# One product that spreads the maxima, output chunks per feature chunk, and fewer, wider accumulating transfers in an adaptive-layer FFN kernel

### What is the reference?

```python
def cond(x, ada_emb, base_layer, w1, b1, w2, b2, ln_g, ln_b):        # x (8, 1024, 512)
    h = gelu(layernorm(ada_emb, ln_g, ln_b) @ w1 + b1, approximate=False)
    x_a, x_b = split(h @ w2 + b2, 2, axis=-1)                        # each (8, 512, 8)
    layer = base_layer[None] + einsum('bdr,bkr->bdk', x_a, x_b)
    return x + einsum('btc,bco->bto', x, layer)

def quant_fp8(v):                                                    # one scale for the whole tensor
    scale = min(448 / max(max(abs(v)), 1e-12), 448)
    return clip(v * scale, -448, 448).astype(float8_e4m3fn), 1 / scale

def ffn(y, weight, bias):                                            # weight (512, 512)
    w8, w_scale = quant_fp8(weight)
    y8, y_scale = quant_fp8(y)
    return ((y8 @ w8.T) * (y_scale * w_scale) + bias).astype(bfloat16)

out = x + ffn(cond(x, cond_1024, ...), weight, bias)
```

### What was edited?

- The maxima of the 128 partitions are spread to all partitions by one product (the column of maxima, broadcast, against the identity), and one reduction gives the maximum on every partition. Before, one product made a row, a reduction one number, and a second product spread it. A column of 1e-12 in `tile_max` replaces the clamp.
- Half of tile 0's first chunk is scaled on VectorE, beside ScalarE.
- In tile 0 each feature chunk is multiplied into all four output chunks before the next one, where before the output chunks 2 and 3 came after all feature chunks of 0 and 1.
- An accumulating DMA carries two chunks: 9 transfers for 18 chunks, where 20 transfers carried 20.
- 14 chunks are added on VectorE, where it was 12: chunks 2 and 3 of tile 3 are new, with their x loaded after the last layer product. Their stores go in pairs, but for tile 7.
- From tile 2 on the three rounding passes run over a whole tile each, where it was two halves each, and the order of the scaling and the additions among them differs.
- Short bursts of products without use (`keep_clock`) also run before the spreading product.

```diff
@@ -20,7 +20,8 @@
 STACKS = B // PER_STACK
 LN_EPS = 1e-5
 FP8_MAX = 448.0
-BY_DMA = {0: (0, 1), 1: (0, 1, 2, 3), 2: (0, 1, 2, 3), 3: (0, 1, 2, 3), 4: (0, 1, 2, 3), 5: (0, 1)}
+BY_DMA = {0: (0, 1), 1: (0, 1, 2, 3), 2: (0, 1, 2, 3), 3: (0, 1), 4: (0, 1, 2, 3), 5: (0, 1)}
+ON_DVE = ((0, 2), (0, 3), (3, 2), (3, 3), (5, 2), (5, 3), (6, 0), (6, 1), (6, 2), (6, 3), (7, 0), (7, 1), (7, 2), (7, 3))
 BANKS = (0, 4, 2, 6)
 
 
...
@@ -252,13 +247,18 @@
 
         def resid(t, j):
 
-            return {0: y[:, LAST, j, :], B - 3: resid_two[:, j % 2, :], B - 2: resid_four[:, j, :],
-                    B - 1: resid_last[:, j, :]}[t]
+            if t == 0:
+                return y[:, LAST, j, :]
+            home, first = {3: (resid_low, 2), 5: (resid_two, 2), 6: (resid_four, 0), 7: (resid_last, 0)}[t]
+            return home[:, j - first, :]
+
+        def ffn_pair(t, j):
+
+            home = scaled[:, j // 2, :] if t == 0 else y[:, t - 1, j // 2, :]
+            return home.bitcast(bf16).rearrange("p (j n) -> p j n", j=2)
 
         def ffn(t, j):
-
-            home = scaled[:, j // 2, :] if t == 0 else y[:, t - 1, j // 2, :]
-            return home[:, T // 2 * (j % 2):T // 2 * (j % 2 + 1)].bitcast(bf16)
+            return ffn_pair(t, j)[:, j % 2, :]
 
         block = ctx.enter_context(nc.Block())
 
@@ -311,25 +311,34 @@
 
 
             sp.wait_ge(layer_lo_ready, 2 * LAST + 2)
-            sp.dma_start(resid_two[:, :, :], x[B - 4, :, 2:4, :]).then_inc(resid_in[B - 3], 16)
-            sp.dma_start(resid_four[:, :, :], x[B - 3]).then_inc(resid_in[B - 2], 16)
+            sp.dma_start(resid_two[:, :, :], x[4, :, 2:4, :]).then_inc(resid_in[5], 16)
+            sp.dma_start(resid_four[:, :, :], x[5]).then_inc(resid_in[6], 16)
 
             sp.wait_ge(y_mm, 4 * LAST + 2)
-            sp.dma_start(resid_last[:, :, :], x[B - 2]).then_inc(resid_in[B - 1], 16)
+            sp.dma_start(resid_last[:, :, :], x[6]).then_inc(resid_in[7], 16)
+
+            sp.wait_ge(y_mm, 4 * B)
+            sp.dma_start(resid_low[:, :, :], x[2, :, 2:4, :]).then_inc(resid_in[3], 16)
 
             stores = 0
-            for t in (0, B - 3, B - 2, B - 1):
-                for j in range(KC):
-                    if j in BY_DMA.get(t, ()):
-                        continue
-                    parts = [slice(N * h, N * (h + 1)) for h in range(HALVES)] if t == LAST and j == KC - 1 \
-                        else [slice(0, T)]
-                    for cols in parts:
+            for n, (t, j) in enumerate(ON_DVE):
+                b = t - 1 if t else LAST
+                if t < LAST:
+
+                    if j % 2:
+                        sp.wait_ge(added, n + 1)
+                        both = {0: y[:, LAST, 2:4, :], 3: resid_low[:, :, :], 5: resid_two[:, :, :],
+                                6: resid_four[:, j - 1:j + 1, :]}[t]
+                        sp.dma_start(out[b, :, j - 1:j + 1, :], both).then_inc(stored, 16)
                         stores += 1
-                        sp.wait_ge(added, stores)
-                        sp.dma_start(out[t - 1 if t else LAST, :, j, cols], resid(t, j)[:, cols]).then_inc(stored, 16)
-
-            sp.wait_ge(added_by_dma, 16 * sum(len(chunks) for chunks in BY_DMA.values()))
+                else:
+                    parts = [slice(N * h, N * (h + 1)) for h in range(HALVES)] if j == KC - 1 else [slice(0, T)]
+                    for h, cols in enumerate(parts):
+                        sp.wait_ge(added, n + 1 + h)
+                        sp.dma_start(out[b, :, j, cols], resid(t, j)[:, cols]).then_inc(stored, 16)
+                        stores += 1
+
+            sp.wait_ge(added_by_dma, 16 * sum(len(chunks) // 2 for chunks in BY_DMA.values()))
             sp.wait_ge(stored, 16 * stores)
 
 
...
@@ -382,10 +391,10 @@
 
             pool.wait_ge(copied, 16 * len(BY_DMA))
             for t, chunks in BY_DMA.items():
-                for j in chunks:
-
-                    pool.wait_ge(ffn_ready, KC * t + j + 1)
-                    pool.dma_start(out[t - 1 if t else LAST, :, j, :], ffn(t, j), accum_op=ALU.add)\
+                for j in chunks[::2]:
+
+                    pool.wait_ge(ffn_ready, KC * t + j + 2)
+                    pool.dma_start(out[t - 1 if t else LAST, :, j:j + 2, :], ffn_pair(t, j), accum_op=ALU.add)\
                         .then_inc(added_by_dma, 16)
 
 
@@ -554,8 +563,10 @@
 
                     act.wait_ge(q_rounded, c - 1)
                 act.activation(scaled[:, c % 2, 0:N], head[:, :] if c == 0 else ps[:, 4 + c, :], ACT.Copy,
-                               scale=y_scale).then_inc(y_scaled, 1)
-                act.activation(scaled[:, c % 2, N:T], ps[:, c, :], ACT.Copy, scale=y_scale).then_inc(y_scaled, 1)
+                               scale=y_scale).then_inc(y_scaled, 2 if c == 0 else 1)
+                if c:
+                    act.activation(scaled[:, c % 2, N:T], ps[:, c, :], ACT.Copy, scale=y_scale)\
+                        .then_inc(y_scaled, 1)
             for h in range(2):
                 scale_y(1, h)
             act.wait_ge(unscale_ready, 1)
...
@@ -821,47 +832,45 @@
 
 
             dve.wait_ge(y_maxed, 4 * B + 1)
+            dve.wait_ge(least_max_there, 1)
             dve.tensor_reduce(part_max[:, :], tile_max[:, :], AX.X, ALU.max).then_inc(part_max_ready, 1)
 
-            dve.wait_ge(max_row, 1)
-            dve.tensor_reduce(all_max[:, :], ps_row, AX.X, ALU.max).then_inc(all_max_ready, 1)
-
-            dve.wait_ge(max_bcast, 1)
-            dve.tensor_scalar(sc[:, 4:5], ps_bcast, 1e-12, None, ALU.max).then_inc(max_steps, 1)
+            dve.wait_ge(maxima_spread, 1)
+            dve.tensor_reduce(sc[:, 4:5], ps_maxima, AX.X, ALU.max).then_inc(max_steps, 1)
             dve.wait_ge(max_steps, 1)
             dve.reciprocal(sc[:, 5:6], sc[:, 4:5]).then_inc(max_steps, 1)
             dve.wait_ge(max_steps, 2)
             dve.tensor_scalar(y_scale, sc[:, 5:6], FP8_MAX, FP8_MAX, ALU.mult, ALU.min).then_inc(scale_ready, 1)
             dve.wait_ge(scale_ready, 1)
+            dve.tensor_scalar(scaled[:, 0, N:T], ps[:, 0, :], y_scale, None, ALU.mult).then_inc(first_chunk_scaled, 1)
             dve.reciprocal(sc[:, 7:8], y_scale).then_inc(max_steps, 1)
-            dve.wait_ge(max_steps, 3)
-            dve.tensor_scalar(unscale, sc[:, 7:8], w_unscale, None, ALU.mult).then_inc(unscale_ready, 1)
-
 
             def scale_y(t, h):
                 dve.tensor_scalar(y[:, t - 1, 2 * h:2 * h + 2, :], y[:, t - 1, 2 * h:2 * h + 2, :], y_scale, None,
                                   ALU.mult).then_inc(y_scaled_dve, 1)
 
-            def round_up(t, h, par):
+            def round_up(t, par, h=None):
+
                 if t >= 2:
 
                     dve.wait_ge(ffn_mm, 4 * t - 4)
-                if t >= 2 and h == 1:
                     dve.wait_ge(y_scaled_dve, t - 1)
-                else:
-                    dve.wait_ge(y_scaled, 2 * KC + (h + 1 if t == 1 else t + 1))
-                dve.tensor_scalar(q_half(par, h).bitcast(i16), high_half(y[:, t - 1, 2 * h:2 * h + 2, :]), HALF_STEP,
-                                  None, ALU.add).then_inc(q_rounded, 2)
-
-            def cut(t, h, par):
-                dve.wait_ge(q_rounded, KC * t + 2 * h + 2)
-                dve.tensor_scalar(q_half(par, h).bitcast(i16), q_half(par, h).bitcast(i16), KEEP_MASK, None,
-                                  ALU.bitwise_and).then_inc(q_cut, 2)
-
-            def small_steps(t, h, par):
-                dve.wait_ge(q_cut, KC * t + 2 * h + 2)
-                dve.tensor_scalar(q_half(par, h), q_half(par, h), TO_SMALLEST_STEP, TO_SMALLEST_STEP,
-                                  ALU.add, ALU.subtract).then_inc(q_ready, 2)
+                dve.wait_ge(y_scaled, 2 * KC + (h + 1 if t == 1 else t + 1))
+                at = slice(0, KC) if h is None else slice(2 * h, 2 * h + 2)
+                dve.tensor_scalar(y_q[par][:, at, :].bitcast(i16), high_half(y[:, t - 1, at, :]), HALF_STEP,
+                                  None, ALU.add).then_inc(q_rounded, KC if h is None else 2)
+
+            def cut(t, par, h=None):
+                dve.wait_ge(q_rounded, KC * t + (KC if h is None else 2 * h + 2))
+                at = slice(0, KC) if h is None else slice(2 * h, 2 * h + 2)
+                dve.tensor_scalar(y_q[par][:, at, :].bitcast(i16), y_q[par][:, at, :].bitcast(i16), KEEP_MASK, None,
+                                  ALU.bitwise_and).then_inc(q_cut, KC if h is None else 2)
+
+            def small_steps(t, par, h=None):
+                dve.wait_ge(q_cut, KC * t + (KC if h is None else 2 * h + 2))
+                at = slice(0, KC) if h is None else slice(2 * h, 2 * h + 2)
+                dve.tensor_scalar(y_q[par][:, at, :], y_q[par][:, at, :], TO_SMALLEST_STEP, TO_SMALLEST_STEP,
+                                  ALU.add, ALU.subtract).then_inc(q_ready, KC if h is None else 2)
 
             def add_x(t, j):
 
@@ -876,21 +885,29 @@
             def second(t, par):
```

(87 more changed lines are left out.)

### What did one profiled run look like?

The page is one execution under the profiler, slowest core; times in us unless marked ns, Lnnn a source line. Parts: engine busy times, 40 slices in busy tenths (PEclk is TensorE's granted clock), DMA queues, the critical chain, the costliest instruction groups (busy, mean ns, idle before and its releaser), DMA issues.

```text
span 303.0 us, 3414 instructions
## 1 busy us (share of the span) xinstructions
PE 281.6 (93%) x1318; PEld 193.2 (64%) x1318; DVE 200.7 (66%) x213; ACT 137.9 (46%) x130; POOL 34.6 (11%) x43
## 2 busy tenths in 40 slices
PE   7999996989999999999999999999996999999940
PEld 2767532457888888888888888888882344444410
DVE  4872023188689596597197197196926999998970
ACT  3343002164325427425425425424005999999640
POOL 1270000000000000000000000000000067764000
PEclk9999999899999999999999999999999999999995
DMA  7999999992299000799880000003950079999997
GB/s 244 390 408 409 410 409 398 403 423 118 77 445 426 26 1 0 290 405 407 286 276 3 0 0 0 0 0 107 365 221 0 3 144 228 293 300 278 286 402 286
DMA packets 14459, 69.42 MB, mean 229 GB/s; under 512 B 1632, under 2 KB 1632, under 8 KB 12528
## 3 DMA queue, kind: packets, MB, share of 16 engines
q1 hardware_dynamic: 10976, 58.74, 50.5%
q0 software_dynamic: 2880, 10.49, 14.4%
q10 hardware_dynamic: 592, 0.04, 0.1%
HBM read 52.49 MB, written 27.26 MB: 263 GB/s over the span
## 4 chain that ended last, share of the span: by engine, by line
PE 76%; DMA 6%; DVE 6%; ACT 4%; issue 3%; DVEq 0%; POOL 0%; ACTq 0%; POOLq 0%
PE ps L1121 49%; PE ps L1169 12%; DMA y<-in_w 6%; PE ps L1011 4%; PE ps L973 3%; PE ps L935 3%; PE ps L1091 2%; PE ps L1024 2%; ACT y L521 2%; PE ps L1031 1%; DVE resid_four L874 1%; ACT scaled L556 1%; ACT scaled L558 1%; PE ps L1045 1%; DVE resid_two L874 1%
## 5 line engine op out<-in xcount | busy, mean ns | idle before, releaser
L1121 PE MATMUL ps<-part_hi,layer_hi 128*128 128x512 f32 x216 | 84.3, 390 | 0.4 <-DVE layer_lo L688 0.4
L1121 PE MATMUL ps<-part_lo,layer_hi 128*128 128x512 f32 x216 | 84.1, 389 | 0.0
L1121 PE MATMUL ps<-part_hi,layer_lo 128*128 128x512 f32 x216 | 84.0, 389 | 0.0
L1169 PE MATMUL ps<-y_q,w_q 128*128 128x512 bf16 x248 | 54.4, 379 | 1.4 <-ACT scaled L558 0.8
L713 DVE TENSOR_REDUCE tile_max<-y (+1 forms) x28 | 33.8, 1215 | 29.0 <-ACT y L464 29.0
L1121 PEld LDWEIGHTS ps<-part_hi,layer_hi 128*128 128x128 f32 x216 | 40.6, 188 | 9.4 <-issue 1.1
L1121 PEld LDWEIGHTS ps<-part_hi,layer_lo 128*128 128x128 f32 x216 | 40.5, 188 | 8.4
L1121 PEld LDWEIGHTS ps<-part_lo,layer_hi 128*128 128x128 f32 x216 | 40.6, 188 | 8.2
L1169 PEld LDWEIGHTS ps<-y_q,w_q 128*128 128x128 bf16 x248 | 23.9, 98 | 31.9 <-DVE y_q L913 1.6
L454 ACT ACTIVATE part_hi<-y 128x2048 fp32r (+1 forms) x13 | 24.9, 1913 | 26.5 <-PE ps L1121 26.5
L605 DVE TENSOR_TENSOR part_lo<-y,part_hi 128x2048 fp32r<-128x2048 f32 x15 | 34.6, 2309 | 2.8 <-ACT part_hi L417 1.6
(11 more groups left out here) (139 smaller groups left out, 252.3 us busy)
## 6 DMA issues: line engine op xcount, KB each, us to landing
y<-in_w SPq DMA_DIRECT2D x7, 2048.0 KB, 24.1
y<-in_x SPq DMA_DIRECT2D x6, 2048.0 KB, 11.7
out<-y POOLq DMA_DIRECT2D x18, 512.0 KB, 12.5
y<-in_w SPq DMA_DIRECT2D x4, 1024.0 KB, 11.4
y<-in_x SPq DMA_DIRECT2D x3, 1024.0 KB, 14.6
out<-in_x SPq DMA_DIRECT2D x2, 1024.0 KB, 23.0
resid_four<-in_x SPq DMA_DIRECT2D x1, 2048.0 KB, 9.6
resid_last<-in_x SPq DMA_DIRECT2D x1, 2048.0 KB, 7.6
```

Source lines behind the costliest of these rows:

```text
L1121: last = pe.matmul(ps[:, first_bank + c, :], w_part, x_part[h][:, k, :], start=(k == 0 and w_part is w_hi and x_part is part_hi), stop=(k ...
L1169: last = pe.matmul(ps[:, BANKS[j] + h, :], w_q[:, k, P * j:P * (j + 1)], y_q[par][:, k, N * h:N * (h + 1)], start=(k == 0), stop=(k == KC ...
```

### What were the times without the change?

| | before |
|---|---|
| time, median of 3 (us) | 303.57 (302.6 to 304.33) |
| profiled execution, its own time (us) | 304.98 |
| its span (us) | 303.0 |
| TensorE busy in the span | 281.6 us, 93% |
| VectorE | 200.7 us, 66% |
| ScalarE | 137.9 us, 46% |
| GpSimd | 34.6 us, 11% |
| DMA, bytes moved | 69.42 MB, mean 229 GB/s |
| mean granted TensorE clock | 0.979 |

### What happened to the run time?

Faster: a run takes 0.69% less time than it did.

| | before | after |
|---|---|---|
| time, median (us) | 303.08 | 300.77 |
| ratio, 95% interval | | 0.9931 (0.991 to 0.9952) |
| profiled execution, its own time (us) | 304.98 | 302.05 |
| its span (us) | 303.0 | 300.3 |
| end of the last VectorE addition in it (us) | 293.34 | 293.35 |

The change saves 2.3 us, 0.7%. In some executions, the two profiled ones above among them, TensorE's granted clock averages only 0.63 of full speed from 52 to 56 us (0.62 after), in part at the lower of its two levels, 1.2 and 2.4 GHz, though TensorE was busy for half of the 4 us ahead of it as in the others, and all that follows comes about 1.6 us later than in traces where it stays at 1.00.

What follows compares the result with a forecast made beforehand. The prediction took the DMA backlog, not the products, to set the end: -1.7 us from the DMA engines and up to -1 us more from longer packets and the earlier start, giving 300.9 us, 297.5 to 302.9 in 8 of 10 cases.

Steps and rivals of the forecast that it cites:

- the earlier start: FFN stage: tile 1 starts about 1.3 us earlier, mostly lost to the DMA backlog; with longer packets up to 1 us.
- The bound: End of the FFN stage: the DMA backlog, with engines fully busy from about 244 to 300.5 us, sets the end, not products.
- the moved chunks: FFN output: two chunks go from accumulating transfers (2.18 us each) to stores from SBUF (1.31 us each), 1.7 us less DMA work.
- a delay by VectorE: FFN tiles with some 0.7 us to spare: two more 1.2 us additions; a TensorE stall there would hide behind the DMA.
- the head start of the chain: Before tile 0's output: one reduction and one product fewer save about 0.75 us, halved scaling of chunk 0 about 0.6 us.
- the wait for two chunks: First accumulating transfer: waits one more ScalarE eviction of 1.1 us, so the DMA engines start at about the same moment.
- The ways in which it could have been slower: Accumulating transfers: two-chunk ones moving fewer bytes per second; 5% more on 18 chunks costs 2 us, giving 304 us; slower 0.06.

### Why the time was right, and its reasons only in part

**The forecast time** was 300.9 us and 300.77 us was measured, 0.9931 of the time before (0.991 to 0.9952). Its split into parts was wrong, and that the sum came out is in part luck: 1.7 us for two moved chunks was too much, and the earlier start, called mostly lost, was worth about a microsecond.

**What made the kernel faster.** Two parts of about the same size. The shorter chain from the maxima to tile 0's first output chunk is worth 0.9 to 1.3 us, by an earlier output stage: with all accumulating transfers and additions as before, the kernel took 302.50 us with the old chain and 301.64 us with the new. Moving two chunks from an accumulating DMA to a VectorE addition is worth 0.5 to 1.3 us: 301.64 us became 300.55 us with transfers of one chunk, 302.10 us became 300.77 us with transfers of two. The transfers of two chunks themselves gain nothing: 300.55 us without them, 300.77 us with them.

**The bound was read rightly before, and it moved.** The prediction held that DMA work not yet done sets the end, not the products. Before, the last addition ended at 293.34 us of a span of 303.0, and the DMA engines were full until about 300.5; after, the last addition ended at the same 293.35 us and the span at 300.3. So the gain was in the DMA engines' end, as said. But after the change little of the earlier work is left to shorten: without tile 4's four accumulated chunks (its output then holds x alone), 8.1 us of DMA work less, the time fell only 1.8 us, to 298.95. What is left is the burst of the last three tiles: VectorE's ten last chunks, 5.24 MB, are stored from 284.23 us on, and at about 420 GB/s they need 12.5 us. Without tile 4's chunks the engines were nearly idle when this burst came (a share of 0.10) and drained 69.4 us after the reduction that closes the maxima; the changed kernel drained only 0.6 us later than that, the kernel before 2.6 us later. The Trainium skill, page "DMA: Bandwidth & Descriptors", section "Where 436 GB/s comes from", gives 435 GB/s as the ceiling of the SBUF ports, but has the HBM side bind at about 358 GB/s, one core's half of its stack, for transfers between HBM and SBUF; the trace agrees with the first and not with the second, with 406 to 434 GB/s in the stretches of 2 us where only stores ran, from one core.

**The term that was mis-sized: the moved chunks.** The prediction took 2 x (2.18 - 1.31) = 1.7 us, the difference of two averages of DMA time. The runs gave 0.5 to 1.3 us. Those averages are shares of packet time, and such shares add up to more than the time that passes: 108.6% where only accumulating transfers ran. By bytes, a chunk of 0.524 MB takes 1.88 us at the 278 GB/s of that stretch and 1.25 us at the 420 GB/s of the stores; two chunks are then worth 1.3 us, the top of what the runs gave. Nor are the two additions free: with 14 additions the first store of the last ten chunks was issued 55.86 us after the reduction that closes the maxima, with 12 it was 55.08 us, all else equal. The prediction had said that a delay by VectorE would hide behind the DMA. Where the burst is nearly the end, as after the change, it does not quite: as the two traces are read, what VectorE does later, the burst does later.

**The step that failed: the head start of the chain.** The prediction put the gain of the chain at 1.3 us (0.75 us from the maxima, 0.6 us from scaling chunk 0 in two halves) and held that the wait for two chunks would use most of it up, since the DMA engines would begin at about the same moment. The chain gave 0.5 us up to the scale, 1.0 us at the first product and 0.8 us at the first one of tile 1. GpSimd did issue the first transfer 14.2 us after the reduction that closes the maxima, as before. But the bytes moved 1.3 us later than before, since this issue took 2.50 us and ended 0.1 us behind VectorE's rounding pass of full width (242.80 to 245.10 us); the prediction had no such term. That loss was paid back early: from 18 to 32 us after the reduction the DMA engines moved 3.61 MB, before 3.28 MB. And the first transfer's moment is not a lever by itself: with only the first pair split, the rate fell to 141 GB/s behind it, as the next pair came no earlier, and the kernel took 300.36 us, where an earlier start at equal work asked for 299.0. What counted was that the whole output stage came earlier: with transfers of one chunk and nothing moved, the new chain brought GpSimd's first issue, the first store of the last ten chunks and VectorE's last addition all 1.04 to 1.05 us forward.

**The ways in which it could have been slower did not occur.** A transfer of two chunks did not move fewer bytes per second: 284 GB/s where only such transfers ran, 278 GB/s with transfers of one chunk. The 7% by the share of packet time (2.03 against 2.18 us a chunk) overstates the difference.

**What stays open.** Rounding at full width and the stores in pairs, without the other parts, gave 302.50 us, 0.9989 of the time before with an interval from 0.9963 to 1.0015, though the one profile ended 1.0 us sooner after the reduction that closes the maxima. How much of the 2.3 us is theirs is not settled. Nor was the kernel run with the rounding in halves and the rest of the change kept, which would show what the long first issue costs.

### What carries over to other kernels?

Where a queue is the bound, ask what enters it last: a backlog is shortened by moving work out only until a final burst, here 5.24 MB of stores at 420 GB/s, becomes the end. Price a transfer by the bytes that the queue moves in a stretch where only its kind runs, not by the share of packet time; the run that moves just that transfer tests the price. A transfer that waits for two pieces loses at the start about what it gains later; whether splitting only the first one pays depends on whether the next comes early enough. And where GpSimd issues transfers, see what VectorE runs beside each issue: a longer pass there can hold the transfer back.

### What did the runs show of the hardware?

- An issue of one accumulating transfer of 1 MB of output took GpSimd 2.50 us for the first and 1.09 us for the second; before, two of half that size took 2.63 us together. The Trainium skill, page "DMA: Bandwidth & Descriptors", section "SWDGE vs HWDGE vs iDMA", says that VectorE in a two-port mode can lock GpSimd out of the memory it writes descriptors to. The trace agrees in so far as each of the nine issues after the change ended 0.08 to 0.13 us behind the end of a VectorE pass beside it, the slow one behind the rounding pass that ran from 242.80 us for 2.30 us. With the rounding at full width and one chunk a transfer, the second issue also took 2.48 us, where it was 1.15 us with the rounding in halves. No run changes VectorE's pass alone, and no trace shows its mode.
- Accumulating chunks alone moved mostly at 270 to 290 GB/s by the count of bytes in the trace, stores alone at 406 to 434 GB/s, with the engines' share about 1.0 to 1.1 in both: a full DMA share tells nothing of the rate.
